# Second expert weights copied to a ring of two by GpSimd, and four row buffers in place of five

**Profiler page.** One profiled execution on the slowest core, in us unless ns is written; L12 is line 12 of the kernel. 1 busy time (PEld: TensorE's weight loads), 2 busy tenths in 40 slices (PEclk: granted clock), 3 DMA queues, 4 the chain that ended last, 5 costly groups with the idle time before them and its releaser, 6 DMA issues.

```text
span 1423.9 us, 21713 instructions
## 1 busy us (share of the span) xinstructions
PE 1243.7 (87%) x8430; PEld 463.2 (33%) x8435; DVE 602.5 (42%) x1515; ACT 1088.5 (76%) x1023; POOL 149.7 (11%) x175
## 2 busy tenths in 40 slices
PE   5799999999999996989987578899999999998885
PEld 3322222222222222988654222222222222222422
DVE  6545444335435422521344566624324322332457
ACT  2499999999999994446321178899999999999362
POOL 2230000000000420247220000000000000000120
PEclk8799999999999997999988679999999999999998
DMA  2112502121120322122000100000000000000001
GB/s 68 44 46 68 175 31 89 60 60 60 60 78 14 113 79 68 49 70 61 16 17 1 36 0 1 1 1 1 1 1 1 1 1 1 1 1 1 1 1 30
DMA packets 62739, 50.15 MB, mean 35 GB/s; under 512 B 14237, under 2 KB 60024, under 8 KB 62632
## 3 DMA queue, kind: packets, MB, share of 16 engines
q1 hardware_dynamic: 60584, 44.50, 10.3%
q0 software_dynamic: 2048, 4.20, 1.0%
HBM read 39.41 MB, written 9.27 MB: 34 GB/s over the span
## 4 chain that ended last, share of the span: by engine, by line
PE 57%; ACT 15%; issue 13%; DVE 12%; POOL 1%; DMA 1%; SPq 0%; DVEq 0%; POOLq 0%; ACTq 0%
PE ps L1414 20%; ACT sb_pr L1065 14%; PE ps L1394 12%; PE ps L1553 3%; PE ps L1562 3%; PE ps L1308 2%; PE ps L1586 2%; PE ps L1572 2%; DVE sb_pr L2095 2%; DVE sb_yb L1831 2%; DVE ps L2102 1%; PE ps L1692 1%; PE ps L1316 1%; DVE sb_hib L1811 1%; PE ps L1302 1%
## 5 line engine op out<-in xcount | busy, mean ns | idle before, releaser
L1065 ACT ACTIVATE sb_pr<-ps 128x1536 f32<-128x1536 f32 (+1 forms) x684 | 934.1, 1502 | 58.1 <-PE ps L1394 52.5
L1414 PE MATMUL ps<-sb_pr,sb_vh 128*9 128x512 f32 x3072 | 408.2, 604 | 1.5 <-DVE sb_pr L2095 1.3
L1394 PE MATMUL ps<-sb_qst,sb_kst 32*128 32x512 f32 (+3 forms) x1664 | 274.6, 478 | 37.2 <-ACT sb_pr L1065 27.5
L1394 PEld LDWEIGHTS ps<-sb_qst,sb_kst 32*128 32x128 f32 x1664 | 109.5, 185 | 389.1 <-ACT sb_pr L1065 348.4
L2095 DVE TENSOR_TENSOR sb_pr<-sb_pr,sb_tb 128x1024 f32<-128x1024 f32 (+7 forms) x108 | 111.1, 1063 | 78.9 <-ACT sb_pr L1065 77.5
L1414 PE MATMUL ps<-sb_pr,sb_vlo 128*9 128x512 f32 x1024 | 136.0, 603 | 2.6 <-DVE sb_pr L2095 2.5
L1394 PE MATMUL ps<-sb_qst,sb_kB 32*128 32x512 f32 (+3 forms) x576 | 103.3, 471 | 22.8 <-ACT sb_pr L1065 22.4
L2102 DVE TENSOR_TENSOR ps<-ps,sb_dtri 128x384 f32<-128x384 f32 (+2 forms) x128 | 52.1, 430 | 115.9 <-PE ps L1394 115.9
L1116 ACT ACTIVATE sb_hb<-ps,sb_wring 128x128 f32<-128x128 f32 x184 | 52.5, 368 | 52.6 <-PE ps L1553 52.5
L1394 PEld LDWEIGHTS ps<-sb_qst,sb_kB 32*128 32x128 f32 x576 | 41.2, 187 | 154.6 <-ACT sb_pr L1065 140.0
L2108 DVE COPY sb_ot<-ps 128x512 f32<-128x512 f32 x32 | 22.1, 691 | 154.7 <-PE ps L1414 154.7
(11 more groups left out here) (308 smaller groups left out, 1094.5 us busy)
## 6 DMA issues: line engine op xcount, KB each, us to landing
sb_tb<-relrows SPq DMA_DIRECT2D x32, 768.0 KB
sb_wres<-in_L_ffn_W_dram SPq DMA_DIRECT2D x16, 256.0 KB, 6.0
hs<-sb_zrow SPq DMA_DIRECT2D x1, 2944.0 KB, 15.3
ys<-sb_ysb SPq DMA_DIRECT2D x46, 64.0 KB, 1.5
sb_xn<-hs SPq DMA_DIRECT2D x5, 256.0 KB, 2.8
sb_hsb<-hs SPq DMA_DIRECT2D x5, 256.0 KB, 4.6
sb_x<-in_L_attn_x_dram SPq DMA_DIRECT2D x4, 256.0 KB, 4.2
sb_w<-in_L_ffn_sW_dram SPq DMA_DIRECT2D x4, 256.0 KB, 5.3
```

The lines of the kernel that those rows point to most:

```text
L1065: a_.activation(probs(L, lo, hi), ps[:, b:b + hi - lo, :], ACT.Exp).then_inc(exp_done[L], 1)
L1394: last = mm(ps[:, n % (SL * SLOTS), lo:hi], keys(v, g)[part, P * kb:P * (kb + 1)], qst[part, b % 2, v, lo:hi], start=True, stop=True)
L1414: last = mm(ps[32 * h:32 * h + VM, 6 + b % 2, :], v_[:, kb, GH * g + h, 0:VM], probs(L, GH * t + h, GH * t + h + 1)[:, 0, :], start=(kb == ...
```

**Timings so far.**

- median of 3 runs: 1430.3 us (1429.69 to 1434.21)
- the profiled execution: 1425.6 us, its span 1423.9 us
- TensorE busy: 1243.7 us (87%)
- ScalarE busy: 1088.5 us (76%)
- VectorE busy: 602.5 us (42%)
- GpSimd busy: 149.7 us (11%)
- hidden products, L1553: 368 matmul instructions, 51.5 us busy
- output products, L1562: 368 matmul instructions, 51.7 us busy
- the blocks, in the span: about 562 to 677 us

**Reference program.**

```
h      = layernorm(x) * (1 + cb) + sb
shared = mean over 2 shared experts of  gelu(h @ sW1 + sb1) @ sW2 + sb2
gates  = h @ rW + rb
vals, idx = top_k(gates, 2);  p = softmax(vals)
w      = sum over the 2 of p * onehot(idx)            # token x 8
y[e]   = gelu(h @ W1[e] + b1[e]) @ W2[e] + b2[e]      # 128 -> 512 -> 128, 8 experts
x      = x + gb * (shared + sum over e of w[:, e] * y[e])
...    # then attention and a second mixture of experts of layer 1
```

**Patch.** GpSimd gets a second copy for each block: W2 of the block's expert goes from `wres` into `w2ring`, which holds two blocks. It is issued two blocks behind the first copy, and waits until the output products that used the same place are done. TensorE no longer loads an address; it waits for that copy and reads `w2ring` at constant addresses. The row buffers go from five to four, and one small tensor moves in the allocation order.

```diff
-HS, HX = 5, 2
+HS, HX = 4, 2
...
             wring = sb("wring", [P, RW, HID0 + KT0], scope=s0)
+            w2ring = sb("w2ring", [P, 2, KT0 * D], scope=s0)
...
+        beyond = sb("beyond", [P, CW // 2])
         sel1 = sb("sel1", [PARTS * E1, E1, M1], BF16)
-
-        beyond = sb("beyond", [P, CW // 2])
...
+            def second_of(b):
+
+                if b >= 2:
+                    pool.wait_ge(y0_psum, b - 1)
+                at = pool.value_load(wix[0:1, b:b + 1], min_val=0, max_val=(E0 - 1) * WROW)
+                g.tensor_copy(w2ring[:, b % 2, :], wres[:, bass.ds(at + HID0 + KT0, KT0 * D)]).then_inc(w2_copied, 1)
+
...
                 weights_of(b)
+                if b >= 2:
+                    second_of(b - 2)
                 if LATE_SPREAD <= b < LATE_SPREAD + TC:
...
                     collect(*first[b - FIRST_COLLECT])
+            for b in range(NBLK - 2, NBLK):
+                second_of(b)
             for c, i in first[NBLK - FIRST_COLLECT:]:
                 collect(c, i)
             fold_shared()
...
                 if b >= 2:
                     pe.wait_ge(y0_read, b - 1)
-                at = pe.value_load(wix[0:1, b:b + 1], min_val=0, max_val=(E0 - 1) * WROW)
+                pe.wait_ge(w2_copied, b + 1)
                 for k in range(KT0):
-                    last = mm(ps[:, 3 + b % 2, 0:P], hb[:, b % HB, P * k:P * (k + 1)],
-                              wres[:, bass.ds(at + (HID0 + KT0 + D * k), D)], start=(k == 0), stop=(k == KT0 - 1))
+                    last = mm(ps[:, 3 + b % 2, 0:P], hb[:, b % HB, P * k:P * (k + 1)], w2ring[:, b % 2, D * k:D * (k + 1)],
+                              start=(k == 0), stop=(k == KT0 - 1))
                 last.then_inc(y0_psum, 1)
```

More of the change, by code:

```diff
@@ L526, in adaln_two_layers @@
         attended, late_psum, late_read = sem("attended"), sem("late_psum"), sem("late_read")
-        w_loaded, w_copied, shared_loaded = sem("w_loaded"), sem("w_copied"), sem("shared_loaded")
+        w_loaded, w_copied, w2_copied, shared_loaded = sem("w_loaded"), sem("w_copied"), sem("w2_copied"), sem("shared_loaded")
         rows_loaded = [sem(f"rows_loaded{i}") for i in range(HS)]
```

**Forecast.** TensorE was taken to set the pace in the blocks, with GpSimd's end holding the shared experts' step; -6.5 us of closed gaps plus 2.9, 3.1 and 1.3 of copies gave +0.8 us, so 1431 us, range 1424 to 1438.

**Outcome.** The edit cost 0.59% of the run time.

| | before | changed |
|---|---|---|
| median of 20 runs | 1429.72 us | 1437.45 us |
| range of the runs | 1422.7 to 1434.7 | 1429.04 to 1441.96 |
| the profiled execution, its span | 1425.6, 1423.9 us | 1431.19, 1429.5 us |
| TensorE busy / GpSimd busy | 1243.7 / 149.7 us | 1244.5 / 177.8 us |

The ratio is 1.0059, with a 95% interval of 1.0045 to 1.0073: the changed kernel is slower by 0.6%, where 1431 us and no change were forecast.

What follows compares the result with a forecast made beforehand.

Steps and rivals of the forecast that it cites:

- The gaps ahead of the output products: TensorE in the blocks: idle ahead of every second output product, put on the address load; twenty gaps of 0.50, 10.0 us.
- Four row buffers cost nothing: Row loads: four buffers should cost nothing, as a group is still loaded about eight blocks ahead of its use.
- A copy costs GpSimd about 0.65 us: GpSimd, each block: another copy of 0.62 us, about 0.65 with issue; two fit in plain blocks of some 1.9 us.
- scatters and gathers cannot take it in: GpSimd: in two places, among the late scatters and among the gathers, two copies a block do not fit.
- The stretch of the late scatters: GpSimd: copies already 3.02 us apart with TensorE waiting; four more copies in the way cost about 2.9 us.
- the two copies behind the loop: GpSimd behind the gather loop: two added copies there add 1.3 us.
- the nine gather steps: GpSimd, 645.65 to 664.57: steps of 2.10 us become about 2.45 with the second copy, 3.1 us more.
- About 13 of 20: -6.5 us: Blocks ahead of the gathers: only the gaps there help when closed, about 13 of the 20, gaining 6.5 us.
- GpSimd's end counts: End of the stage: the shared experts' step waits for GpSimd's folded weights, last by 1.9 us.
- buy nothing: TensorE's later gaps: they close too, but behind GpSimd, and gain no time.
- a shift of 0.8 us: Sum of the forecast's terms: -6.5 + 2.9 + 3.1 + 1.3 = +0.8 us.
- The 1437.6 us that the forecast gave for a failed gain: Slower side: address load does not fill the gap, nothing gained, GpSimd's 7.3 us stay; slower by over 0.3% had 0.25.

**Why the prediction was wrong.**

The change made the kernel slower, 1437.45 us against 1429.72 (ratio 1.0059), where 1431 us and no difference were forecast. The main cause: the added copies push GpSimd's end of the stage back. The shared experts' scaled weights are ready 118.8 us after the first weight copy; in the kernel before it was 116.4 us, and 114.6 with four row buffers alone. TensorE, which is through with its blocks, waits 6.55 us for them (1.67 before), and in that idle stretch its granted clock falls (to 0.69 of full speed over the wait and 0.54 behind it; 1.00 before), so that the next four products take 6.71 us in place of 3.70. With the scaling moved ahead of GpSimd's last gathers, and every copy still in place, the wait and the slow products vanish and the changed kernel takes 1426.65 us.

- **The gaps ahead of the output products come from the address that TensorE loads itself, and close with constant addresses: they closed.** The plain blocks run without idle time, 1.79 us each. The change replaced the load and the tensor that is read at once, so that it is the load was not tested apart.
- **Four row buffers cost nothing: not contradicted.** That part alone in the kernel before took 1429.56 us, ratio 1.0004 (0.9982 to 1.0026).
- **A copy costs GpSimd about 0.65 us, and scatters and gathers cannot take it in: right in kind.** The stretch of the late scatters grew by 3.2 us (2.9 forecast), the two copies behind the loop cost 1.3 (1.3), the nine gather steps 1.9 (3.1). The forecast's own terms give less than it summed: four copies of 0.65 us are 2.6, and 1.75 + 0.65 is 2.40 us a gather step and not 2.45, so 2.7 for nine; a step took 2.31. With the copies of the last twelve blocks cut to four columns GpSimd ended 3.4 us sooner and the kernel took 1434.71 us.
- **"About 13 of 20: -6.5 us", what GpSimd gains by the gaps that close ahead of the gathers: mis-sized.** Against the kernel before with four row buffers GpSimd got 2.3 us, 0.8 ahead of the scatters and 1.5 between them and the gathers. (Against the profile of the kernel before it is 4.1, but 1.8 of that is its first blocks, which ran longer at the lower clock in that one execution.) Ahead of the scatters VectorE's chain for the late tokens sets the pace: a TensorE without gaps arrives early and waits 2.46 us for it, 0.32 before. Between scatters and gathers TensorE did gain 3.5 us over 14 blocks (26.70 us against 30.19), but a gather now stands behind a second copy, and that copy waits for the output products of the block four back; before, its turn came with that block's Gelus.
- **GpSimd's end counts, TensorE's later gaps "buy nothing" behind it, and the sum goes on at the old pace: this step failed.** The forecast saw that the shared experts' step waits for GpSimd, but priced the late end as a shift of 0.8 us. The end came 2.4 us later, 4.25 against the kernel before with four row buffers, and TensorE, with its gaps closed, reached the wait 2.5 or 0.7 us sooner by the same two measures; together they make the wait 4.9 us longer. What so long an idle stretch costs afterwards was left out: 3.0 us of slow products. Filling the wait with six unused products, GpSimd unchanged, brought them back to 3.70 us and the kernel to 1433.47 us.

With GpSimd's end and 3.0 us for the clock the loss comes to 5.4 us by the profile of the kernel before and to 7.3 by that of the kernel before with four row buffers; the medians differ by 7.7. The clock falls behind one of the shorter waits that the change opened, too: TensorE waits 2.97 us for a second copy at the first late scatter, and the next four hidden products take 1.91 us in place of 1.06. GpSimd keeps its pace there, and no run shows that this reaches the end. The 1437.6 us that the forecast gave for a failed gain is met by number only: the gaps did close.

**What to carry to other kernels.**

Work moved from a busy engine to an idle one has to be followed to that engine's last signal of the stage; the idle engine may own a late one, as GpSimd does here with 11% busy time. A wait of TensorE is to be priced with what follows it: here 6.55 us of waiting cost 3.0 us more in products at the lower clock. And a gain on TensorE counts only as far as the next engine that paces it; before summing gaps, look for waits that sit just under the surface. One profile can also hold an accident of its own, here 1.8 us in the first blocks of the kernel before; a second profile of the same stage shows it.

**What the runs showed of the hardware that was not expected.**

TensorE's clock fell behind waits well under 6.55 us. In all five profiles of kernels with the second copies TensorE waits 2.55 to 2.98 us at the first late scatter, and the granted clock falls to between 0.50 and 0.54 for 2 to 3 us behind it. Timeline of TensorE in the changed kernel, and a stretch (us, busy time and instructions of each engine, granted clock, DMA share, GB/s):

```profile
607.70 1.54 PE L1573 MATMUL ps<-sb_w2ring,sb_hb 128*128 128x128 f32 x8 [2.97 <-POOL sb_w2ring L923]
...
609.88 1.91 PE L1564 MATMUL ps<-sb_hTb,sb_wring 128*128 128x128 f32 x8
```

```profile
609.00:612.00 3.00, 3.00 (x18) 3.00 (x17) 1.10 (x2) 0.11 (x1) 2.83 (x4) 0.56 0.41 120
```

Behind the wait of 2.46 us for the late tokens' rows it stayed at 1.00 in four of the five and fell to 0.57 in one; behind waits of 1.41 to 1.67 us it stayed at 1.00.

GpSimd's copies hold up small VectorE operations. In the changed kernel three operations on 128x4 elements take 0.42 to 0.46 us. Timeline of VectorE:

```profile
578.28 0.42 DVE L1782 TENSOR_SCALAR sb_rs_v<-sb_meanvar 128x4 f32<-128x4 f32 x1
...
579.35 0.44 DVE L1788 SCALAR_TENSOR_TENSOR sb_rs_t<-sb_rs_y 128x4 f32<-128x4 f32 x1
...
580.02 0.46 DVE L1790 SCALAR_TENSOR_TENSOR sb_rs_y<-sb_rs_t,sb_rs_y 128x4 f32<-128x4 f32 x1
```

and of GpSimd in the same stretch:

```profile
578.06 0.62 POOL L916 COPY sb_wring<-sb_wres 128x516 f32 x1
579.17 0.61 POOL L923 COPY sb_w2ring<-sb_wres 128x512 f32 x1 [0.49 <-issue]
579.85 0.63 POOL L916 COPY sb_wring<-sb_wres 128x516 f32 x1
```

Each of them ends within 0.02 us of the copy beside it: 578.70 and 578.68, 579.79 and 579.78, 580.48 and 580.48. The same operations take 0.15 to 0.17 us where no copy runs. The chain of the late tokens' norm, from its statistics to the normed rows, grew from 6.7 us (576.46 to 583.16) to 7.8 (576.97 to 584.81), with four of its small operations held up in place of one and its last four taking 1.83 us in place of 1.40; TensorE waits for its end. The Trainium skill's page "SBUF — State Buffer", section "Who interferes with whom", states that a VectorE instruction with two SBUF inputs contends with a GpSimd instruction that reads SBUF, that one in a 2-port mode contends with GpSimd as well, and that there the one issued first holds the shared ports for the whole instruction while the other fully blocks. This trace agrees for the second and third of these operations, which have two inputs and start behind the copy; in which mode the first one ran is not shown.
